# One block with constants, normalisation, projections and scan, the input loaded in order of time

### What is the reference?

```python
xn = (x - mu) * jax.lax.rsqrt(var + LN_EPS) * ln_w + ln_b        # per row of 128
x_proj = jnp.einsum('bld,ed->ble', xn, in_proj_w)                # 512 outputs
x_ssm, gate = jnp.split(x_proj, 2, axis=-1)                      # 256 + 256
A = -jnp.clip(jnp.exp(A_log), -10.0, -0.01)
def step(h, x_t):                                                # h: 32 x 256 x 16
    h = jnp.clip(h * A[None] + x_t[:, :, None] * Bm[None], -10.0, 10.0)
    y = jnp.einsum('bid,id->bi', h, C)
    return (h, y)
out = (out_f + out_b) * 0.5 * jax.nn.silu(gate)                  # forward and reverse scan
return jnp.einsum('bli,di->bld', out, out_proj_w)
```

### What was edited?

The three blocks ahead of the scan become one with it. The input is loaded by time tiles of four steps x 32 sequences = 128 rows into `xr`, the first and the last tile ahead of the rest, and the constants of the scan are made beside the loads, some on another engine. Each pair of tiles is normalised, turned and projected just ahead of the fill that reads it; the pairs 3 to 6 follow the fill of chunk 2, and the gate's projections are made one pair a chunk during the scan. VectorE takes half of the first chunk's copies. The root is computed with Ln and Exp. The copy of x for the residual is loaded last.

```diff
-    zeroed, loaded = core.sem("const_zeroed"), core.sem("const_loaded")
-    with nc.Block() as block:
...
-            sp.dma_start(core.x_tm[:, :, :], core.dram["x"].rearrange("b t d -> (b t) d")
-                         .rearrange("(n p) d -> p n d", p=T2)).then_inc(loaded, 16)
-            sp.wait_ge(loaded, 16)
...
-                sp.dma_start(win[:, :], d["L0_attn_in_proj_wT"]).then_inc(loads, 16)
-                sp.dma_start(lnw[:, :], d["L0_attn_ln"]).then_inc(loads, 16)
-
-                sp.dma_start(bcol[:, :, :], d["L0_attn_B_mat"].rearrange("(h p) s -> p h s", p=P)).then_inc(loads2, 16)
-                sp.dma_start(c_gp[:, 0, :], d["L0_attn_C_mat"].rearrange("(g i) s -> g (i s)", i=CPG)).then_inc(loads2, 16)
-                sp.dma_start(c_gp[:, 1, :], d["L0_attn_A_log"].rearrange("(g i) s -> g (i s)", i=CPG)).then_inc(loads2, 16)
-                sp.dma_start(wout[:, :, :], d["L0_attn_out_proj_wT"].rearrange("(h p) d -> p h d", p=P)).then_inc(loads2, 16)
-                sp.wait_ge(loads, 32)
...
-        stage_norm(core, "l0n", residual=False, gain=lnw[:, 0:1], shift=lnw[:, 1:2],
-                   outT=lambda c: (xnT[:, :, c * BC:(c + 1) * BC].rearrange("p t b -> p b t"),
-                                   lambda ap: ap.rearrange("p (b t) -> p b t", t=L)))
...
-                def _(act):
-                    act.wait_ge(turned, 2)
-                    act.activation(cA[:, 0, :], pu[:, 0, 0:NG], ACT.Copy, scale=0.5).then_inc(got, 1)
-                    act.activation(cA[:, 1, :], pu[:, 0, NG:2 * NG], ACT.Exp).then_inc(got, 1)
...
-                    ve.tensor_copy(core.selector[:, :, :], over(spread[0:96, :].unsqueeze(2), [96, 32, P]))
-                    for h in range(2):
-                        ve.tensor_tensor(eb[:, h, :, :, :].rearrange("p j i s -> p (j i) s"),
-                                         over(spread[:, :].unsqueeze(2), [P, RB, DS]),
-                                         over(bcol[:, h, :].unsqueeze(1), [P, RB, DS]), ALU.mult)
...
+            def filling(n):
+
+                return (s["filled_ve"], n // 2 + 1) if n < FILLS and n % 2 else (s["filled"], n // 2 + 1 if n < FILLS else n - SHARED + 1)
+
+            PAIRS = NCH // 2
+            REST = slice(1, NCH - 1)
             with nc.Block() as block:
+                @block.sync
+                def _(sp):
+                    def load_x(tiles, sem):
+                        for k in range(TC):
+                            src = d["x"].rearrange("b (j t) d -> t b j d", t=TC)[k]
+                            sp.dma_start(xr[k * B:(k + 1) * B, tiles, :], src[:, tiles, :]).then_inc(sem, 16)
+
+                    sp.dma_start(bcol[:, :, :], d["L0_attn_B_mat"].rearrange("(h p) s -> p h s", p=P)).then_inc(loads_p, 16)
+                    load_x(pair_of_chunks(0), x_first)
+                    sp.dma_start(lnw[:, :], d["L0_attn_ln"]).then_inc(loads_w, 16)
+                    sp.dma_start(win[:, :], d["L0_attn_in_proj_wT"]).then_inc(loads_w, 16)
+                    load_x(REST, x_rest)
+                    sp.dma_start(c_gp[:, 0, :], d["L0_attn_C_mat"].rearrange("(g i) s -> g (i s)", i=CPG)).then_inc(loads_x, 16)
+                    sp.dma_start(c_gp[:, 1, :], d["L0_attn_A_log"].rearrange("(g i) s -> g (i s)", i=CPG)).then_inc(loads_x, 16)
+                    sp.dma_start(wout[:, :, :], d["L0_attn_out_proj_wT"].rearrange("(h p) d -> p h d", p=P)).then_inc(loads_late, 16)
+                    sp.dma_start(core.x_tm[:, :, :], d["x"].rearrange("b t d -> (b t) d")
+                                 .rearrange("(n p) d -> p n d", p=T2)).then_inc(loads_late, 16)
+                    sp.wait_ge(loads_late, 32)
...
+                    pool.wait_ge(s["spread"], 1)
+                    pool.wait_ge(loads_p, 16)
+                    for h in range(2):
+                        last = pool.tensor_tensor(eb[:, h, :, :, :].rearrange("p j i s -> p (j i) s"),
+                                                  over(spread[:, :].unsqueeze(2), [P, RB, DS]),
+                                                  over(bcol[:, h, :].unsqueeze(1), [P, RB, DS]), ALU.mult)
+                    last.then_inc(s["eb"], 1)
...
+                    pool.wait_ge(s["rstd"], 2)
+                    pool.tensor_tensor(shift[:, REST], mv[:, REST, 0], rstd[:, REST], ALU.mult).then_inc(s["shift"], 1)
+                    pool.wait_ge(s["shift"], 1)
+                    pool.tensor_scalar(shift[:, REST], shift[:, REST], -1.0, None, ALU.mult).then_inc(s["shift"], 1)
...
+                    def turn(p):
+                        pe.wait_ge(s["normed"], p + 1)
+                        if p:
+                            pe.wait_ge(s["xT"], p)
+                        for r in range(2):
+                            last = pe.transpose(py[:, r * P:(r + 1) * P], xr[:, p if r == 0 else NCH - 1 - p, :], core.ident[:, :])
+                        last.then_inc(s["xturned"], 1)
+
+                    def project(p, first):
+                        k = p if first == 0 else 2 * PAIRS - 1 - p
+                        if k:
+                            pe.wait_ge(s["x_kept"], k)
+                        if first == 0:
+                            pe.wait_ge(s["xT"], p + 1)
+                        for h in range(2):
+                            at = (first + h) * P
+                            last = pe.matmul(pg[:, h * 2 * P:(h + 1) * 2 * P], win[:, at:at + P], xnT[:, pair_of_chunks(p), :],
+                                             start=True, stop=True)
+                        last.then_inc(s["x_made"], 1)
...
                     def inputs(c):
-                        if c in (0, RC):
-                            pe.wait_ge(x_kept, 8 if c else 4)
+                        if c < RC:
+                            pe.wait_ge(s["x_kept"], c + 1)
...
+                    pe.wait_ge(s["built"], 1)
+                    turn(0)
+                    pe.wait_ge(loads_w, 32)
+                    project(0, 0)
+                    pe.wait_ge(loads_x, 32)
+                    for k in range(2):
+                        pe.transpose(pu[:, NPU - 1, k * NG:(k + 1) * NG], c_gp[:, k, :], core.ident[0:NG, 0:NG]).then_inc(s["turned"], 1)
+                    pe.wait_ge(s["eb"], 1)
+                    pe.wait_ge(s["got"], 2)
                     inputs(0)
-                    for k in range(4, 8):
-                        project(k)
-                    inputs(1)
-                    inputs(2)
-                    for k in range(8, 16):
-                        project(k)
+                    for c in range(1, RC):
+                        turn(c)
+                        project(c, 0)
+                        inputs(c)
+                    for p in range(RC, PAIRS):
+                        turn(p)
+                        project(p, 0)
+                    pe.wait_ge(s["xT"], PAIRS)
                     for c in range(NCH):
+                        if c < PAIRS:
+                            project(PAIRS - 1 - c, 2)
                         sums(c)
                         if c + RC < NCH:
                             inputs(c + RC)
...
+                    load_tables(nc, act, LN_EXP_TABLES)
+
+                    def root(k, tiles):
+                        act.wait_ge(s["moments"], k + 1)
+                        if k == 0:
+                            act.wait_ge(s["const"], 2)
+                        act.activation(rstd[:, tiles], mv[:, tiles, 1], ACT.Ln, bias=core.eps_ln[:, :]).then_inc(s["lnv"], 1)
+                        act.wait_ge(s["lnv"], k + 1)
+                        act.activation(rstd[:, tiles], rstd[:, tiles], ACT.Exp, scale=-0.5).then_inc(s["rstd"], 1)
+
+                    def normalise(p):
+                        act.wait_ge(s["shift"], 2)
+                        for j in (p, NCH - 1 - p):
+                            last = act.activation(xr[:, j, :], xr[:, j, :], ACT.Identity, bias=shift[:, j:j + 1], scale=rstd[:, j:j + 1])
+                        last.then_inc(s["normed"], 1)
+
+                    def take_turned(p):
+                        act.wait_ge(s["xturned"], p + 1)
+                        if p == 0:
+                            act.wait_ge(loads_w, 32)
+                        act.activation(xnT[:, pair_of_chunks(p), :], py[:, 0:2 * P].rearrange("p (r x) -> p r x", r=2), ACT.Identity,
+                                       bias=lnw[:, 1:2], scale=lnw[:, 0:1]).then_inc(s["xT"], 1)
+
+                    def keep(p, first):
+                        k = p if first == 0 else 2 * PAIRS - 1 - p
+                        act.wait_ge(s["x_made"], k + 1)
+                        act.activation((xs if first == 0 else gate)[:, :, pair_of_chunks(p), :],
+                                       pg[:, :].rearrange("p (h r x) -> p h r x", h=2, r=2),
+                                       ACT.Copy if first == 0 else ACT.Silu).then_inc(s["x_kept"], 1)
...
+                                if c == 0 and gl % 2:
+                                    continue
...
```

(160 more changed lines are left out.)

88 lines of the change are left out of this document (12 added, 76 removed).

### What did one profiled run look like?

The page is one execution under the profiler, slowest core; times in us unless marked ns, Lnnn a source line. Parts: engine busy times, 40 slices in busy tenths (PEclk is TensorE's granted clock), DMA queues, the critical chain, the costliest instruction groups (busy, mean ns, idle before and its releaser), DMA issues. The chain is left out here.

```text
span 1271.7 us, 22967 instructions
## 1 busy us (share of the span) xinstructions
PE 1026.8 (81%) x8295; PEld 741.4 (58%) x8295; DVE 1018.9 (80%) x2095; ACT 709.8 (56%) x1498; POOL 584.8 (46%) x894
## 2 busy tenths in 40 slices
PE   2989988447699999999998698472688888768696
PEld 1556544144599999999998567220233333536555
DVE  4699999865599889988886548669999999577575
ACT  3877644025466666666664152354677777237453
POOL 2100000002688888888884131100799999135360
PEclk9998799778799999999999789696799999879989
DMA  1000000011311211111200010000200000000001
GB/s 43 1 1 2 2 1 1 1 33 78 115 42 74 75 69 67 68 69 73 75 1 1 1 23 1 1 0 1 64 1 1 1 1 1 1 1 3 3 0 30
DMA packets 16850, 32.50 MB, mean 26 GB/s; under 512 B 5072, under 2 KB 11968, under 8 KB 16736
## 3 DMA queue, kind: packets, MB, share of 16 engines
q1 hardware_dynamic: 16736, 31.02, 7.2%
HBM read 30.10 MB, written 0.92 MB: 24 GB/s over the span
## 5 line engine op out<-in xcount | busy, mean ns | idle before, releaser
L2106 POOL TENSOR_TENSOR m_h_in<-m_dtu,m_bs 128x448 f32<-128x448 f32 x128 | 144.4, 1147 | 82.0 <-DVE m_dtu L2150 65.6
L2173 DVE TENSOR_TENSOR_SCAN m_hs<-msp_da,m_h_in 128x448 f32<-128x448 f32 x128 | 136.2, 1080 | 1.9 <-ACT msp_da L2133 1.0
L672 DVE SCALAR_TENSOR_TENSOR l0r_u<-l0r_u,l0r_a_col 128x1024 f32<-128x1024 f32 x110 | 136.4, 1285 | 0.0
L1054 POOL TENSOR_TENSOR bl_sc<-bl_sc,bl_topall 125x1456 f32<-125x1456 f32 x32 | 105.3, 3290 | 58.1 <-ACT bl_topall L1216 58.0
L627 ACT ACTIVATE l0r_u<-l0rp_pu 128x512 f32<-128x512 f32 x224 | 112.0, 641 | 34.3 <-PE l0rp_pu L563 34.2
L2069 PE MATMUL msp_py<-m_hc,ident 128*128 128x448 f32 x256 | 117.6, 543 | 0.0
L766 POOL MEMSET bq_lT<- 128x256 f32 x1 | 0.3, 313 | 236.3 <-POOLq L107 236.3
L563 PE MATMUL l0rp_pu<-l0r_xs,l0r_eb 32*128 32x256 f32 x896 | 104.3, 437 | 4.9 <-ACT l0r_u L627 4.1
L1291 PE MATMUL bl_pS<-b_qw,bl_xcT 128*125 128x112 f32 x768 | 104.0, 278 | 0.0
L2124 ACT ACTIVATE m_bs<-msp_pb 128x448 f32<-128x448 f32 x128 | 69.3, 542 | 57.7 <-PE msp_pb L2053 56.2
L563 PEld LDWEIGHTS l0rp_pu<-l0r_xs,l0r_eb 32*128 32x128 f32 x896 | 71.7, 196 | 37.8 <-ACT l0r_u L627 28.4
(11 more groups left out here) (403 smaller groups left out, 2532.6 us busy)
## 6 DMA issues: line engine op xcount, KB each, us to landing
b_xc<-in_ctx SPq DMA_DIRECT2D x16, 750.0 KB
bl_more<-in_ctx SPq DMA_DIRECT2D x16, 750.0 KB
x_tm<-in_x SPq DMA_DIRECT2D x1, 896.0 KB, 6.2
cw_cT<-in_ctx_headT SPq DMA_DIRECT2D x1, 896.0 KB
out_dram<-x_tm SPq DMA_DIRECT2D x4, 224.0 KB, 2.5
w_up<-in_L_ffn_w SPq DMA_DIRECT2D x1, 512.0 KB, 4.1
w_down<-in_L_ffn_w SPq DMA_DIRECT2D x1, 512.0 KB, 5.3
l0s_win<-in_L_attn_in_proj_wT SPq DMA_DIRECT2D x1, 256.0 KB, 2.6
```

Source lines behind the costliest of these rows:

```text
L672: ve.scalar_tensor_tensor(state(c, i, r), prev, a_col[:, :], state(c, i, r), ALU.mult, ALU.add).then_inc(step_done, 1)
L1054: pool.tensor_tensor(sc[0:KP, n % 3, :, :], sc[0:KP, n % 3, :, :], over(topall[0:KP, n % 2, :].unsqueeze(1), [KP, KT + 1, QR]), ALU.subtra ...
L2106: pool.tensor_tensor(h_in[:, n % NU, :], dtu[:, half, cols], bs[:, n % NU, :], ALU.mult).then_inc(s["db"], 1)
L2173: ve.tensor_tensor_scan(hs[:, n % NU, :], da[:, n % 2, 0:CH], h_in[:, n % NU, :], 0.0, ALU.mult, ALU.add).then_inc(s["scan"], 1)
```

### How long did it take before?

| | us |
|---|---|
| time, median of three runs | 1274.92 |
| the profiled execution, its own time | 1273.36 |
| its span | 1271.7 |
| VectorE busy in the span | 1018.9 |
| TensorE busy in the span | 1026.8 |
| ScalarE busy in the span | 709.8 |

### Faster or slower?

The edit cost 0.56% of the run time.

The kernel became slower: 1281.72 us median (six runs, 1277.8 to 1283.72) against 1274.24 us (six runs), a ratio of 1.0056 with a 95% interval of 1.0036 to 1.0076. The span of the profiled execution went from 1271.7 to 1282.0 us.

What follows compares the result with a forecast made beforehand. VectorE's scan was taken as the bound: 1275 us, less 24 for the earlier start, plus 10 for the wait at chunk 3, gave 1261 us. The range was 1252 to 1268 in 8 of 10, faster by over 0.5% with 0.87.

Steps and rivals of the forecast that it cites:

- The bound, VectorE's scan, and the sum as start gained less waits: First 44 us and the scan: VectorE bounds; the scan ends earlier by its start's gain, less waits between chunks.
- The scan starts near 20 us, 24 us gained: Ahead of the scan: tiles land near 10 us, first fill begins near 14.5, scan starts near 20 instead of 43.75.
- A pair costs ScalarE about 3.2 us, a fill 8, so chunks 1 and 2 come in time: ScalarE's supply: chunks 1 and 2 stand at 11.5 and 23 us after scan start, needed by 12.0 and 26.4.
- Chunk 3 comes 10 us late, behind four pairs, the selector, a table load, the sums' copy and the gate: ScalarE ahead of chunk 3's fill: chunk 3 stands near 51 us, needed by 40.8; VectorE waits some 10 us.
- Later chunks cost ScalarE 11 us, so nothing more is lost: Scan after chunk 3: ScalarE needs about 11 us a chunk against VectorE's 14.4, so no further loss.
- The strongest way to slower, a pair of 6 us and 1283 us: Scan's supply: chunks 1 and 3 late by 27 us in all, first fill held to 25 us; slower given 0.04.

### Why was the prediction wrong?

The main cause of the measured outcome: the change starts the scan 21.9 us earlier (21.82 instead of 43.75 us), but puts the normalising, turning and projecting of later tiles between the fills that feed the scan. ScalarE and TensorE hand these tiles to each other step by step, at 4.93 us a pair of tiles, of which ScalarE works 2.03, and with TensorE at its lower clock (0.53 granted in 25 to 75 us, 0.97 before). VectorE, once it has started, then waits 30.9 us in all, 21.67 of them before the fourth chunk, where it never waited before. Letting four of the pairs overlap through free PSUM banks, with the same instructions, cut that wait to 8.45 us and the kernel to 1267.25 us, below the kernel before (ratio 0.9964); the clock rose with it. Taken one after the other, the causes are told apart: matmuls that only keep TensorE busy brought the clock back and the waits from 30.9 to 21.0 us; from there, overlapping the pairs and moving two things later (the making of a selector on ScalarE, and VectorE's wait for the gate to the instruction that reads it) brought them to 6.5 us, with 8.0 us at the fourth chunk and 5.3 us at the gate. Whether the overlap needs the additional banks, or the new order in the two queues alone, no run shows.

- *The bound, VectorE's scan, and the sum as start gained less waits.* Right to within a microsecond or so: the start of the last gating, less the start of the scan, less the waits, is 211.3 us in the kernel before and 212.4 in the kernel after.
- *The scan starts near 20 us, 24 us gained.* Nearly: 21.82 us, 21.9 gained. The input's last part landed near 11.4 us instead of 10, and the first fill, shared by ScalarE and VectorE, took 6.5 us instead of 5.
- *A pair costs ScalarE about 3.2 us, a fill 8, so chunks 1 and 2 come in time.* This step failed. Measured were 4.93 us a pair (4.24 the first) and 11.4 us from a pair's end to the end of its fill (25.67 to 37.11 us), so chunks 1 and 2 came 3.24 and 1.89 us late. The estimate had no term for TensorE's clock, which read 0.97 in 25 to 75 us before (there the lower level lasted until some 34 us, ahead of the fills) and 0.53 after, where TensorE, between waits for ScalarE, was busy for 35.28 of the 50 us instead of 42.73. With additional matmuls in those waits and nothing else, the clock was 0.97 again, a pair 3.73 us, a fill with its first wait 9.2, the waits 21.0 instead of 30.9 us and the time 1272.95 us (ratio 1.0004). So most of the miss is the clock's, but at the higher level too the two terms were set too low. The Trainium skill, "TensorE: Matmul & The Clock Gate", section "What's actually happening", has it that "the default state is throttled, and activity releases the throttle"; the 0.53 and the 0.97 with the same kernel and more matmuls agree.
- *Chunk 3 comes 10 us late, behind four pairs, the selector, a table load, the sums' copy and the gate.* The mechanism was right, the size was not: the wait was 21.67 us. Chunk 3 stood filled 67.8 us after the scan's start (21.82 to 89.66), not 51. Of these 16.8 us, 8.7 had been built up by the two fills before (chunk 2 stood filled 31.7 us after the start, not 23) and 6.6 came from the four pairs (19.6 instead of 13 us); 5.1 us VectorE had already waited at chunks 1 and 2. ScalarE's rows stand in the program's order, with this fill, from 81.68 us, behind them all. The Trainium skill, "PSUM — Partial Sum Buffer", section "Engine vs sequencer instructions", calls ScalarE's queue "strict FIFO", and the trace agrees. But adding up a queue isn't enough: the selector's 3.60 us counted in the sum and cost nothing, since ScalarE then waited 2.23 us for the first sums on TensorE. With the selector and the gate's wait both moved later chunk 3 still waited 20.77 us.
- *Later chunks cost ScalarE 11 us, so nothing more is lost.* This step failed at one place. ScalarE's rounds after chunk 3 took 12.0 us (its copies of the sums start at 80.59, 92.58 and 104.59 us), and no fill came late. But chunk 7 waited 4.13 us for the gate, for which the sum had no term: VectorE asks for the last of the gate's seven pairs before chunk 7, and that pair is queued on ScalarE behind the fill of chunk 8. With the wait moved to the instruction that reads the gate, and the selector late, it was gone.
- *The strongest way to slower, a pair of 6 us and 1283 us.* The time came near it (1281.72), and its 27 us of waits for fills are the 26.8 measured, but partly by luck: the pair cost 4.93 us and not 6, the fills after chunk 0 11.4 and not 8, the scan did not start late (21.82 and not 25 us), and the gate's 4.13 us came on top. Its 4% was little for a pair cost that no row had fixed.

One more reading turned out wrong. That the order is at fault, and each pair should be made just ahead of its own fill, seemed plain from the 21.67 us; done so, the waits came to 31.0 us and the kernel to 1281.94 us, since ScalarE's round of a chunk with a pair in it was 21.8 us against VectorE's 14.4. At the low clock it was the pace of the handing over, not its place, that set the loss; what the place is worth at the higher clock no run shows. With the pairs overlapped, TensorE kept busy around the first fills, the selector and the gate's wait late, the waits are 6.5 us and the kernel takes 1258.62 us (ratio 0.9888), so the early start is worth its gain once the supply keeps pace.

What stays open is the spread: the six runs of the changed kernel lie between 1277.8 and 1283.72 us, and the profiled one took 1283.72, so the 10 us between the two profiles are 7.5 us between the medians. What varies there no run tells. The shortest of them had the highest mean granted clock (0.904, against 0.897 to 0.901 in the others), but in the kernel before long and short runs show no such order.

### What carries over to other kernels?

Work that is moved from ahead of a loop into it is paid at the loop's supply, so price it by the whole round of the engines that hand it to each other (4.93 us), not by the busy time of one (2.03 us), and compare that with the consumer's pace. Where two engines take turns step by step, look for buffers that are free at that moment and let the next round begin before the last has ended: here this took the ratio to the kernel before from 1.0056 to 0.9964, some 12 us, without one instruction more, the clock that rose with it included. And when an engine gets more waits between its work, read its rows at the clock that it will then be granted, not at the one that it had.

### What did the runs show of the hardware?

The lower clock lasted through the first fills: in the kernel after it read 0.50 in every stretch from 25 to 50 us, with TensorE at work on the matmuls of fills 1 and 2 in most of them (busy for 4.31 and 5.00 of 5 us in the first two), while in the kernel with the pairs overlapped the same projection went from 2.05 us (at 55.63) to 1.03 us (at 57.77) without any additional matmul; in 55 to 60 us TensorE was busy there for 4.57 of 5 us, against 2.73 in the kernel after. And the granted clock of a stretch ahead of the first change can mislead: at 8.14 us the four projection records of the kernel after took 2.05 us, as they do at 0.50, where the window of 5 to 10 us reads 1.00. The kernel before shows the same: two projection records took 1.83 us at 27.76 us, where the window of 25 to 30 us reads 1.00, and 1.02 us at 41.88.
